# V by input tiles, the search for repeated edges behind it, and key rows by one product

**Profiler page.** The page is one execution under the profiler, slowest core; times in us unless marked ns, Lnnn a source line. Parts: engine busy times, 40 slices in busy tenths (PEclk is TensorE's granted clock), DMA queues, the critical chain, the costliest instruction groups (busy, mean ns, idle before and its releaser), DMA issues.

```text
span 495.2 us, 7723 instructions
## 1 busy us (share of the span) xinstructions
PE 449.8 (91%) x2718; PEld 422.5 (85%) x2718; DVE 352.3 (71%) x759; ACT 249.3 (50%) x566; POOL 215.9 (44%) x180
## 2 busy tenths in 40 slices
PE   3999999999999999999999999988799999618892
PEld 3999888999999999899999988868699999617881
DVE  4798778786444458888888884677677777738836
ACT  4654444454333334676676664406466666616421
POOL 7111125476442262687778772000047877830000
PEclk9999999999999999999999999999899999957897
DMA  8899964334343498333333334991000000036003
GB/s 269 305 262 213 411 233 127 106 115 128 125 127 128 127 293 233 49 38 45 43 44 45 43 44 140 287 415 62 0 3 1 2 2 1 1 112 270 1 0 129
DMA packets 26896, 61.64 MB, mean 124 GB/s; under 512 B 13168, under 2 KB 14576, under 8 KB 26352
## 3 DMA queue, kind: packets, MB, share of 16 engines
q1 hardware_dynamic: 14416, 54.78, 32.6%
q0 software_dynamic: 12448, 6.46, 9.8%
HBM read 51.81 MB, written 9.40 MB: 124 GB/s over the span
## 4 chain that ended last, share of the span: by engine, by line
PE 67%; POOL 11%; DVE 10%; DMA 4%; issue 4%; ACT 2%; SPq 1%; DVEq 0%; POOLq 0%; ACTq 0%
PE psum L1088 20%; PE psum L1090 20%; PE psum L1089 19%; POOL tab_score L500 11%; PE psum L1203 3%; PE psum L1124 2%; DMA w_raw<-in_w_stream 2%; DVE p L1019 2%; DMA sc<-tab_score 1%; DMA tab_score<-score_e,idx 1%; DVE sc L1014 1%; DVE w_lo L736 1%; PE psum L1300 1%; DVE at_lo L1027 1%; DVE stats L918 1%
## 5 line engine op out<-in xcount | busy, mean ns | idle before, releaser
L484 POOL DMA_INDIRECT tab_count<-same,idx x51 | 84.5, 1656 | 35.6 <-DMA tab_count<-same,idx 24.0
L466 POOL DMA_INDIRECT tab_mask<-wedge,idx x51 | 54.4, 1067 | 94.5 <-DMA tab_mask<-wedge,idx 73.2
L500 POOL DMA_INDIRECT tab_score<-score_e,idx x51 | 59.0, 1157 | 73.0 <-SPq L402 57.5
L736 DVE TENSOR_TENSOR w_lo<-w_raw,w_hi 128x1024 fp32r<-128x1024 f32 x55 | 67.7, 1232 | 21.3 <-ACT w_hi L512 21.1
L1088 PE MATMUL psum<-xT_hi,w_hi 128*128 128x384 f32 x192 | 66.7, 348 | 8.3 <-DVE w_lo L777 6.5
L1300 PE MATMUL psum<-lr_hi,onehot 128*128 128x260 f32 x306 | 73.4, 283 | 0.0
L1301 PE MATMUL psum<-lr_lo,onehot 128*128 128x260 f32 x306 | 73.3, 282 | 0.0
L1090 PE MATMUL psum<-xT_hi,w_lo 128*128 128x384 f32 x192 | 65.6, 342 | 0.0
L1089 PE MATMUL psum<-xT_lo,w_hi 128*128 128x384 f32 x192 | 65.6, 341 | 0.0
L512 ACT ACTIVATE w_hi<-w_raw 128x1024 fp32r<-128x1024 f32 x55 | 57.8, 1052 | 10.2 <-DMA w_raw<-in_w_stream 8.3
L1300 PEld LDWEIGHTS psum<-lr_hi,onehot 128*128 128x128 f32 x306 | 57.9, 189 | 0.0
(11 more groups left out here) (203 smaller groups left out, 1070.7 us busy)
## 6 DMA issues: line engine op xcount, KB each, us to landing
w_raw<-in_w_stream SPq DMA_DIRECT2D x60, 512.0 KB, 3.7
tab_score<-far SPq DMA_DIRECT2D x2, 2304.0 KB, 15.8
src_row<-in_srcL SPq DMA_DIRECT2D x1, 3264.0 KB, 13.5
dst_row<-in_dstL SPq DMA_DIRECT2D x1, 3264.0 KB, 19.9
sc<-tab_score SPq DMA_DIRECT2D x4, 768.0 KB, 9.2
xT_raw<-in_xT SPq DMA_DIRECT2D x4, 384.0 KB, 4.9
xn<-in_x SPq DMA_DIRECT2D x1, 1536.0 KB, 17.0
xn<-in_bo POOLq DMA_DIRECT2D x3, 512.0 KB, 14.3
```

Of the source, the lines that this page charges most:

```text
L466: eng.indirect_dma_start(tab_mask[i], bass.IndirectOffsetOnAxis(ap=idx0[:, t:t + 1].bitcast(U32), axis=0), wedge[:, t:t + 1], None).then_i ...
L484: eng.indirect_dma_start(tab_count[t % 2], bass.IndirectOffsetOnAxis(ap=idx1[:, t:t + 1].bitcast(U32), axis=0), same[:, t:t + 1], None, co ...
L500: eng.indirect_dma_start(tab_score[t % 2], bass.IndirectOffsetOnAxis(ap=idx1[:, t:t + 1].bitcast(U32), axis=0), score_e[:, NT + t, :], Non ...
L736: eng.tensor_tensor(w_slot(w_lo, wo_lo, down_lo, g), w_raw[:, g % RAW, :], w_slot(w_hi, wo_hi, down_hi, g).bitcast(F32), ALU.subtract).the ...
```

**Starting point.**

| | before |
|---|---|
| median of 3 runs | 499.26 us (495.97 to 503.16) |
| the profiled execution's own time | 496.99 us |
| its span | 495.2 us |
| busy PE, DVE, ACT, POOL | 449.8, 352.3, 249.3, 215.9 us |
| PE in 21 to 60, 60 to 98, 98 to 140, 140 to 200 us | busy 38.76 of 39, 37.98 of 38, 42.00 of 42, 60.00 of 60 |
| DVE in the same stretches | 33.80, 27.88, 27.48, 33.19 us |
| DMA share in 21 to 60 us | 0.97 |
| waits of PE before 200 us | 6.5 us (its start), 1.0 (second piece of x), 0.8 (a_lo) |
| one instruction of DVE: w_lo of a chunk, a_lo from a bank, V2 sum, V2 low part | 1.23, 0.62, 0.68, 0.68 us |
| count scatter on POOL begins | 177.93 us |

**Computes.**

```python
def _build_mask(edge_index, edge_type, edge_type_weights, dtype):
    src, dst = (edge_index[0], edge_index[1])
    w = jax.nn.softplus(edge_type_weights)
    mask = jnp.full((N, N), -jnp.inf, dtype=dtype)
    mask = mask.at[src, dst].set(w[edge_type - 1])
...
q = x @ wq.T + bq
k = x @ wk.T + bk
v = x @ wv.T + bv
q2 = (q @ wiq.T + biq).reshape(N, H, D).transpose(1, 0, 2)
k2 = (k @ wik.T + bik).reshape(N, H, D).transpose(1, 0, 2)
v2 = (v @ wiv.T + biv).reshape(N, H, D).transpose(1, 0, 2)
mask = _build_mask(edge_index, edge_type, edge_type_weights, x.dtype)
scores = jnp.einsum('hnd,hmd->hnm', q2, k2) * scale + mask[None]
attn = jax.nn.softmax(scores, axis=-1)
out = jnp.einsum('hnm,hmd->hnd', attn, v2)
```

**Patch.** V is made input tile by input tile: chunk k holds the weights of input tile k for all outputs, and its products add into eight banks, one for each output tile; all eight are evacuated behind the last chunk. x^T comes in five pieces (1, 1, 2, 2 and 2 tiles) between the first chunks. The groups of edges begin behind V2's first chunk and end in K2, in an order that takes the three mask tables in turn. Their key rows are made by one fp32r product of 384 columns: the right operand holds src and dst of all groups as 34 rows, the other 94 being zero, and the left operand picks the two rows of the group, with the factors 384 and 1. The functions and the orders around them, cut to their core (ScalarE's loops move like VectorE's):

```diff
-MASK_TILES = ET // MASK_TABS
-MASK_LAG = 6
+MASK_GROUPS = -(-EG // MASK_TABS)
+MASK_TILES = [GT * min(MASK_GROUPS, EG - MASK_GROUPS * i) for i in range(MASK_TABS)]
+GROUP_ORDER = [MASK_GROUPS * i + k for k in range(MASK_GROUPS) for i in range(MASK_TABS) if MASK_GROUPS * i + k < EG]
...
+X_PIECES = [slice(0, 1), slice(1, 2), slice(2, 4), slice(4, 6), slice(6, 8)]
+X_PIECE = [0, 1, 2, 2, 3, 3, 4, 4]
...
-                s = slice(2 * c, 2 * c + 2)
+            for c, s in enumerate(X_PIECES):
                 eng.dma_start(xT_raw[:, s, :], xT[:, s, :]).then_inc(x_loaded[c], 16)
                 if c == 0:
                     eng.dma_start(w_raw[:, 0, HALF[0]], w_stream[0][:, HALF[0]]).then_inc(half_loaded, 16)
                     eng.dma_start(w_raw[:, 0, HALF[1]], w_stream[0][:, HALF[1]]).then_inc(w_loaded[0], 16)
-                    eng.dma_start(ints[:], edges).then_inc(small_loaded, 16)
-                    eng.dma_start(w4[:], etw.partition_broadcast(P)).then_inc(small_loaded, 16)
-                    eng.dma_start(colv[:], cols).then_inc(small_loaded, 16)
-            load_chunk(1)
-            for g in range(2, CHUNKS):
+                if c == 1:
+                    load_chunk(1)
+                if c == 2:
+                    load_chunk(2)
+            eng.dma_start(ints[:], edges).then_inc(small_loaded, 16)
+            eng.dma_start(w4[:], etw.partition_broadcast(P)).then_inc(small_loaded, 16)
+            eng.dma_start(colv[:], cols).then_inc(small_loaded, 16)
+            eng.wait_ge(end_clear, 1)
+            eng.dma_start(end_row[0:2 * EG, :], ends).then_inc(end_loaded, 16)
+            for g in range(RAW, CHUNKS):
...
+            split(V2_)
+            split(V2_ + 1)
+            for g in range(V0, V2_):
                 evac(g, a_lo[:, g - V0, :], a_hi[:, g - V0, :], colv[:, BV, g - V0:g - V0 + 1])
-                if g == V0:
-                    edge_values()
+            split(V2_ + 2)
             for g in range(V2_, K0):
                 split(g + AHEAD)
-                dedupe(g - V0 - 2)
+                if g > V2_:
+                    dedupe(g - V2_ - 1)
             def v2_add(i):
 
                 r, c = divmod(i, 2)
@@ -834,7 +891,7 @@
             v2_add(1)
             for i, g in enumerate(range(K0, K2_)):
                 split(g + AHEAD)
-                dedupe(g - V0 - 2)
+                dedupe(g - V2_ - 1)
...
+                dedupe(g - V2_ - 1)
...
                     eng.wait_ge(idx_ready, j - 1)
-                for i in range(GT):
-                    t = GT * j + i
-                    mm = eng.matmul(bank[6 + j % 2][:, P * i:P * i + P], key0[:, t:t + 1].to_broadcast([P, P]), ident[:],
-                                    start=True, stop=True)
-                mm.then_inc(keyrow_ready, 1)
+                t = GROUP_ORDER[j]
+                eng.matmul(bank[6 + j % 2][:, 0:GT * P], end_unit_r[:, t:t + 1].to_broadcast([P, P]), end_row_r[:],
+                           start=True, stop=True).then_inc(keyrow_ready, 1)
 
             every = list(range(FT))
             for g in range(V0, V2_):
+                k = g - V0
+                x = (xT_hi[:, k, :], xT_lo[:, k, :])
                 if g == V0:
-                    eng.wait_ge(half_lo_ready, 1)
-                    for c in range(XP):
-                        if c == XP // 2:
-                            wait_chunk(0)
-                        eng.wait_ge(xlo_ready, c + 1)
-                        project(g, (xT_hi, xT_lo), every[2 * c:2 * c + 2])
-                    eng.wait_ge(keys_ready, 1)
-                    eng.wait_ge(consts, 1)
+                    for half in range(2):
+                        eng.wait_ge((half_lo_ready, w_lo_ready)[half], 1)
+                        eng.wait_ge(xlo_ready, 1)
+                        for j in range(4 * half, 4 * half + 4):
+                            mm = product(bank[j][:, 0:N], chunk(g, slice(j * P, j * P + P)), x, True, False)
                 else:
+                    eng.wait_ge(xlo_ready, X_PIECE[k] + 1)
                     wait_chunk(g)
-                    free_bank(g)
-                    project(g, (xT_hi, xT_lo), every)
-                keyrows(g - V0 - 1)
+                    for j in range(FT):
+                        mm = product(bank[j][:, 0:N], chunk(g, slice(j * P, j * P + P)), x, False, k == FT - 1)
+                        if k == FT - 1:
+                            mm.then_inc(proj_done, 1)
+                if k < FT - 1:
+                    mm.then_inc(v_step, 1)
 
             for g in range(V2_, K0):
                 kt = g - V2_
                 wait_chunk(g)
-                eng.wait_ge(evac_lo, kt + 1)
-                for r in (1, 2, 0) if kt == 0 else range(NT):
-                    if kt == 0 and r == 0:
-                        eng.wait_ge(evac_lo, FT)
+                if kt:
+                    eng.wait_ge(evac_lo, max(kt + 1, 2 * NT))
+                for r in range(NT):
+                    if kt == 0:
+                        eng.wait_ge(evac_lo, 2 * r + 2)
                     a = (a_hi[:, kt, r * P:r * P + P], a_lo[:, kt, r * P:r * P + P])
                     for c in range(2):
                         mm = product(bank[2 * r + c], a, chunk(g, slice(512 * c, 512 * c + 512)), kt == 0, kt == FT - 1)
-                    if g == K0 - 1 or r == (0 if kt == 0 else NT - 1):
+                    if g == K0 - 1 or r == NT - 1:
                         mm.then_inc(v2_done, 1)
-                keyrows(g - V0 - 1)
+                if g == V2_:
+                    eng.wait_ge(end_unit_ready, 1)
+                    eng.wait_ge(end_row_ready, 1)
+                    eng.wait_ge(evac_lo, FT)
+                keyrows(g - V2_)
...
-                keyrows(g - V0 - 1)
+                keyrows(g - V2_)
...
+                keyrows(g - V2_)
```

More of the change, by code:

```diff
@@ L58 @@
 V0, V2_, K0, K2_, Q0, Q2_, O0, DOWN, LR, UP, CHUNKS = 0, 8, 16, 24, 32, 40, 48, 56, 58, 59, 61
-XP = 4
+X_PIECES = [slice(0, 1), slice(1, 2), slice(2, 4), slice(4, 6), slice(6, 8)]
+X_PIECE = [0, 1, 2, 2, 3, 3, 4, 4]
 RAW = 3
@@ L66, with evac_bank @@
 BQ, BK, BV, BIQ, BIK, RMSW = range(6)
+def evac_bank(g):
+    return g if g < V2_ else evac_number(g) % 2
 def evac_number(g):
@@ L75, in evac_number, with gnn @@
     return 40 + g - DOWN
-def gnn(nc, w_stream, xT, x, cols, biv, bo, etw, att, edges, srcL, dstL, out):
+def gnn(nc, w_stream, xT, x, cols, biv, bo, etw, att, edges, ends, srcL, dstL, out):
     ctx = ExitStack()
@@ L161, in gnn @@
         bias_row = at("bias_row", 134 * K, [P, F], F32)
+        end_row = at("end_row", 66 * K, [P, GT * P], I32)
+        end_row_r = at("end_row_r", 67 * K + 512, [P, GT * P], F32R)
+        end_unit = at("end_unit", 69 * K, [P, EG], F32)
+        end_unit_r = at("end_unit_r", 69 * K + 512, [P, EG], F32R)
         eq = at("eq", 96 * K, [P, 2, GT, P], BF16)
@@ L199, in gnn @@
         at_lo = at("at_lo", 90 * K, [P, 2, NT, H1 * P], F32R)
-        x_loaded = [sem(f"x_loaded{i}") for i in range(XP)]
+        x_loaded = [sem(f"x_loaded{i}") for i in range(len(X_PIECES))]
         xn_loaded = sem("xn_loaded")
@@ L216, in gnn @@
         evac_lo = sem("evac_lo")
+        v_step = sem("v_step")
         proj_done = sem("proj_done")
@@ L224, in gnn @@
         pool_step = sem("pool_step")
-        keys_ready = sem("keys_ready")
+        end_clear = sem("end_clear")
+        end_loaded = sem("end_loaded")
+        end_step = sem("end_step")
+        end_unit_ready = sem("end_unit_ready")
+        end_row_ready = sem("end_row_ready")
         softplus_in = sem("softplus_in")
@@ L340, in wait_used @@
         def wait_used(eng, g):
-            if V2_ <= g < K0:
+            if g == V2_ - 1:
+                eng.wait_ge(proj_done, FT)
+            elif g < V2_:
+                eng.wait_ge(v_step, g + 1)
+            elif V2_ <= g < K0:
                 eng.wait_ge(v2_done, g - V2_ + 1 if g < K0 - 1 else FT + NT - 1)
@@ L438, in _ @@
                               base=0, pattern=[[P, NT], [-1, N]], channel_multiplier=1).then_inc(consts, 1)
+            eng.memset(end_row[:], 0).then_inc(end_clear, 1)
+            eng.memset(end_unit[:], 0.0).then_inc(end_step, 1)
+            eng.wait_ge(end_step, 1)
+            eng.affine_select(out=end_unit[:], in_=end_unit[:], compare_op=ALU.not_equal, fill=float(N),
+                              base=0, pattern=[[-1, EG]], channel_multiplier=1).then_inc(end_step, 1)
+            eng.wait_ge(end_step, 2)
+            eng.affine_select(out=end_unit[:], in_=end_unit[:], compare_op=ALU.not_equal, fill=1.0,
+                              base=-EG, pattern=[[-1, EG]], channel_multiplier=1).then_inc(end_step, 1)
             eng.memset(far[:, 0:NN // P], FAR).then_inc(pool_step, 1)
@@ L455, in _ @@
             eng.wait_ge(tab_filled, 16 * MASK_TABS)
-            for step in range(MASK_TILES + MASK_LAG * (MASK_TABS - 1)):
+            for k in range(MASK_TILES[0]):
                 for i in range(MASK_TABS):
```

(104 more changed lines are left out.)

**After the run.** Change in run time: +0.49%.

| | before | after |
|---|---|---|
| median of 20 runs each | 499.68 us | 501.44 us |
| ratio after to before | | 1.0049 (95% interval 1.0025 to 1.0072) |
| the profiled execution's own time | 496.99 us | 503.71 us |
| its span | 495.2 us | 501.9 us |
| PE's first matmul | 6.51 us | 5.24 us |

The kernel became slower by 0.5%, where 491 us had been forecast. Some executions fall into a second, slower state of the chip; every ratio in this document leaves these out, so it can differ a little from the quotient of the medians. So the two traces show where time goes, and the ratios how much. The stages tell the story: V2 begins 9.3 us earlier, and K 0.7 us later.

What follows compares the result with a forecast made beforehand. TensorE was taken to bound the first 200 us: 8.3 us from the key rows plus 1.8 from the start, less 2 of waits in K, gives 8 us, from 499.3 to 491 us, range 485.5 to 495.5.

Steps and rivals of the forecast that it cites:

- the start: Chunk 0: a smaller first x piece, shorter waits and an earlier clock rise, net gain 1.5 to 2 us.
- TensorE sets the end, as long as loads and VectorE keep up: First 200 us: TensorE waits for almost nothing, so work taken from it shortens the kernel; total gain 8 us.
- chunk 3: Near the start: its load now lies behind all of x in the queue, which may cost about 1 us.
- The product: Key rows by one fp32r product of 384 columns: about 0.49 us saved per group, 17 times, 8.3 us.
- The price in K: Deduplication moves seven chunks later into K, where VectorE falls behind; about 2 us come back as waits.
- The rival that was named: VectorE behind in K and starved loads in V cost over 10 us of TensorE waits: 503 us; slower by over 2%: 0.04.

Runs made afterwards that it cites:

- the first four experiments: Fills and x load moved: changed kernel 0.9842, kernel before 1.0065; key rows by one product, kernel before: 1.0006; search ahead of next split, changed kernel: 1.0014.

**Why the prediction was wrong.**

**The main cause.** The changed kernel reached V2 (chunks 8 to 15 of the weight stream) 9.3 us earlier and lost all of it there, because V2's weights came no earlier: the fills of the count and score tables and the load of x, 7.3 MB in all, stand in SyncE's queue among V2's chunks. V2 took 48.5 us instead of 38.5: 9.9 us of waits that were not there before and some 3.4 us at the lower clock, less 3.9 us for its eight cheaper key rows; the small rest is the slower first start behind each wait. With these transfers moved behind V2's loads, and nothing else, the changed kernel took 491.6 us, 0.984 of the kernel before, instead of 501.4 us and 1.005. That is also the forecast time, but not by the forecast sum: the start, for one, gave 4.6 us instead of 1.8.

**"TensorE sets the end, as long as loads and VectorE keep up": the condition was the step that failed.** The forecast took it as met, and put the whole of what TensorE no longer does into the sum. TensorE had no waits in V2 before, and I took that for room. But ScalarE had waited there for chunks 12, 13 and 14 (0.4, 3.0 and 1.3 us): it splits them 12 to 14 us ahead of TensorE's use, and this hides late loads from TensorE until TensorE comes earlier. In the changed kernel ScalarE waited 25.1 us for loads instead of 8.3, over the whole kernel. I had looked for starved loads only at chunk 3 (forecast about 1 us, measured 0.7).

**The second half of the cap is the order of ScalarE and VectorE.** Of TensorE's five waits from 49 to 90 us only the first, 2.3 us, was for a weight chunk. Three, 5.3 us in all, were for the indices of a group, whose search stands behind the split of a late chunk, and the last, 2.2 us, for V2's sum. Per chunk ScalarE splits, VectorE splits and compares, ScalarE counts the comparison and goes on to the next chunk: in V2 such a round takes 3.70 us (splits at 69.42, 73.13 and 76.83 us), of which VectorE is idle for 0.15. TensorE needs 4.3 us for a chunk of V2 with its key row, so the loop makes up only 0.6 us of a delay per chunk. V2's sum, which K's first product waits for, stands behind five such rounds counted from chunk 14's split. So K began 20.18 to 20.19 us behind that split in four traces: the changed one (69.42 to 89.60), the kernel before with only the one product, in two forms (69.79 to 89.98, 67.93 to 88.11), and the changed one without the load of x (66.76 to 86.94). In the kernel before it was 21.4 us; there TensorE did not wait. How much the order costs is not measured apart from the late loads; the one test of it, the search put ahead of the next split in V2, had K begin 2.3 us earlier in its trace and gave 0.3%, which is within the noise.

**The product: 0.49 us a group was right, 8.3 us was not.** The forecast counted 0.49 us for each of 17 groups. With only the key rows by one product in the kernel before, they stood 4.37 us apart in V instead of 4.86, as forecast. But 15 of the 17 groups of the kernel before lie ahead of the cap, and so this kernel gained only 3.1 us (ratio 0.9938), and nothing that can be measured (1.0006) when its operands came 3.7 us late.

**The start was undersized, and did not reach the end.** I forecast 1.5 to 2 us from a smaller first piece of x, less waiting and an earlier clock. V2 began 9.3 us earlier; 4.7 of it are the seven key rows that left V (7 x 0.67), so the start gave about 4.6. TensorE began at 5.24 instead of 6.51 us and ran through chunk 0 without a pause, and its starts went from 0.32 to 0.17 us apart at 8.3 us instead of 15.1: 9 starts at the lower clock instead of 22, about 2 us, which the forecast had left without a size. This did not matter, since the time was lost behind it.

**The lower clock behind waits was left out.** In the changed kernel, behind the waits of 2.3, 4.3 and 2.2 us (for chunk 10, for a group's indices, for V2's sum) the same matmuls stood 0.43 us apart instead of 0.23 (0.32 instead of 0.17 for the last), for 3 to 4 us each. The five waits from 49 to 90 us sum to 9.9 us, and the stretches at the lower of the two levels, 1.2 GHz, cost some 5 us more (9 and 8 starts of 0.2, 11 of 0.15). The Trainium skill, in "TensorE: Matmul & The Clock Gate", section "What's actually happening", has these two levels, 1.2 GHz for an idle engine and 2.4 GHz for a busy one; the trace agrees. Behind the waits of 0.48 to 0.71 us in the same trace the starts stayed 0.23 and 0.17 us apart. The mean granted clock of the changed kernel was 0.95 to 0.96 in each of its 20 executions, and that of the kernel before 0.96 to 0.97 in the 29 beside the first four experiments.

**The price in K was about right.** The forecast was 2 us of waits for VectorE, because the search now falls into K. Measured late in K and at K2's start: 0.57, 0.70 and 0.48 us, all for an evacuation by VectorE, as forecast. They lie beside a larger loss that was not forecast: K took 38.4 us instead of 34.8, of which the lower clock behind the wait for V2's sum is 1.6.

**The rival that was named was close in kind and in time.** "VectorE behind in K and starved loads in V" was put at 503 us, and the median is 501.4. But the starving was in V2, and the forecast gave only 0.04 to the kernel being slower by over 2%. That the time stayed within 2%, to which it gave 0.63, came about for another reason than its own: chunk 14 was split at 69.42 us against 67.47 before, so K began nearly where it had begun, and the gain ahead of it was cut off.

**What stays open.** Which of the transfers costs most is not settled: moving x alone gave about 2.3 us of the 10, and the fills of the count tables and of the score tables were not moved one by one. Nor was V by input tiles run without the rest of the change. That the mechanism needs the change is shown by the reverse: moving the same transfers in the kernel before made it slower (1.0065): in the trace the mask scatters then ended 9 us late, and TensorE waited 4.5 us at the end of Q for a bank that VectorE freed late.

**What to carry to other kernels.**

An engine without waits is not an engine with room ahead of it: before an earlier start or a faster step is counted as a gain, read what the feeding engines waited for in the same stretch, and take the latest load there as a cap until a run shows otherwise. Where loads run several chunks ahead in an order that is also that of other work, a late load delays this work too, by whole rounds of the feeding loop. When compute moves earlier, bulk transfers that are not needed soon have to move behind the weights, and what they then collide with has to be looked at again.

**What the runs showed of the hardware.**

The fills of the two count tables (each 576 KB, and one of 128 single words) are followed by some five us in which the DMA engines move little while they are shown busy. In the changed kernel they were issued from 27.3 to 31.2 us, and 35 to 40 us had 35 GB/s at a share of 0.58. With the fills moved, the hole moved with them: issued from 53.9 us in the changed kernel and from 63.2 us in the kernel before, windows of five us:

```profile
60.00:65.00 5.00, 5.00 (x23) 4.13 (x23) 3.38 (x10) 2.75 (x8) 0.97 (x1) 1.00 0.85 13
```

```profile
70.00:75.00 5.00, 5.00 (x28) 4.25 (x27) 3.37 (x9) 2.25 (x8) 0.00 (x0) 1.00 0.88 38
```

In the kernel before, where they were issued from 31.0 to 34.1 us, it was weaker: 40 to 45 us had 99 GB/s at a share of 0.68. That the fills cause it is inferred from their place alone.

The Trainium skill, in "DMA: Bandwidth & Descriptors", section "Specifications", says that transfers below 512 B are done by reading, changing and writing back; the single words would fall under this, but no run here parts them from the rest of the fill.
